# Dilated attention of the last layer: one PSUM bank and one emptying engine per head for the turned probabilities

## The edit

The turned probabilities of head 0, own and far, go to bank 4 and are emptied by VectorE in two copies. Those of head 1 go to bank 5 and are emptied by ScalarE in two copies. TensorE waits, before it turns a head, only for the engine that emptied the same head's bank of the tile before. The semaphores still count two increments for each tile. The orders on the engines stay otherwise as they were.

```diff
             def turn(n, b, qt, h):
                 u = 2 * qt + h
                 pe.wait_ge(divd, n * UN + (u + 1))
-                at_least(pe, ev_dve, n * UN + u)
-                at_least(pe, ev_act, n * UN + u)
+                at_least(pe, ev_dve if h == 0 else ev_act, n * UN + 2 * qt)
                 for k in range(width(qt) // P):
-                    bank, at = (TB, 0) if k == 0 else (TB + 1, k - 1)
-                    mm = nc.tensor.transpose(ps[:, bank, at * P:(at + 1) * P], probs[qt % 2][h][:, k * P:(k + 1) * P], g.ident[:])
+                    mm = nc.tensor.transpose(ps[:, TB + h, k * P:(k + 1) * P], probs[qt % 2][h][:, k * P:(k + 1) * P], g.ident[:])
                 mm.then_inc(tr, 1)
@@ ScalarE
             def copy_turned(n, b, qt, h):
                 act.wait_ge(tr, n * UN + (2 * qt + h + 1))
                 at_least(act, av, n * KT + (qt - 1))
+                nc.scalar.copy(ownT[qt % 2][h][:], ps[:, TB + h, 0:P]).then_inc(ev_act, 1)
                 c0, c1 = halves(qt)[0], halves(qt)[-1] + 1
-                src = ps[:, TB + 1, 0:(c1 - c0) * P].rearrange("p (c r m) -> p c r m", r=STRIDE, m=RES)
+                src = ps[:, TB + h, P:P + (c1 - c0) * P].rearrange("p (c r m) -> p c r m", r=STRIDE, m=RES)
                 nc.scalar.copy(farT[h][:, c0:c1, :, qt, :], src).then_inc(ev_act, 1)
 
             def slot(n, b, i, more):
                 last = before(n, b, i, 1)
                 exp(n, b, i, 0)
-                if last:
-                    copy_turned(*last, 0)
                 exp(n, b, i, 1)
@@ VectorE
             def copy_turned(n, b, qt, h):
                 dve.wait_ge(tr, n * UN + (2 * qt + h + 1))
                 at_least(dve, av, n * KT + (qt - 1))
-                nc.vector.tensor_copy(ownT[qt % 2][h][:], ps[:, TB, 0:P]).then_inc(ev_dve, 1)
+                nc.vector.tensor_copy(ownT[qt % 2][h][:], ps[:, TB + h, 0:P]).then_inc(ev_dve, 1)
+                c0, c1 = halves(qt)[0], halves(qt)[-1] + 1
+                src = ps[:, TB + h, P:P + (c1 - c0) * P].rearrange("p (c r m) -> p c r m", r=STRIDE, m=RES)
+                nc.vector.tensor_copy(farT[h][:, c0:c1, :, qt, :], src).then_inc(ev_dve, 1)
 
             def slot(n, b, i, more):
...
                 largest(n, b, i, 1)
                 inverse(n, b, i, 0)
                 divide(n, b, i, 0)
-                if last:
-                    copy_turned(*last, 1)
                 for j in IN_SLOT[i] if more else []:
```

More of the change, by code:

```diff
@@ L2012, in _ @@
             end = B * PAIRS - 1
-            copy_turned(end, 1, KT - 1, 0)
             copy_turned(end, 1, KT - 1, 1)
@@ L2096, in _ @@
             copy_turned(end, 1, KT - 1, 0)
-            copy_turned(end, 1, KT - 1, 1)
 def route_to_slots(nc, g, layer, r, experts, top, blocks, dispatch, prefetch):
```

## What the kernel has to compute

```python
def _L3_attn_ref(hidden_states, w_q, w_k, w_v, w_o):       # x is (2, 1024, 128), 16 heads of 64
    q, k, v = [(hidden_states @ w).reshape(B, S, H, Dh) for w in (w_q, w_k, w_v)]
    seg = pos // 64; diff = abs(pos[None, :] - pos[:, None])
    allowed = (seg[None, :] == seg[:, None]) | ((diff > 0) & (diff % 4 == 0) & (diff <= 256))
    scores = einsum('bqhd,bkhd->bhqk', q, k) * scaling + where(allowed, 0.0, -inf)
    attn = softmax(scores, axis=-1)
    return einsum('bhqk,bkhd->bqhd', attn, v).reshape(B, S, H * Dh) @ w_o
```

## Baseline

| what | value |
|---|---|
| profiled execution, time | 1760.29 us |
| profiled execution, span | 1758.5 us |
| the attention's turns (L1898), first to last start | 1186.7 to 1632.5 us |
| busy in 1243 to 1299 us of that stage | PE 52.66, DVE 37.76, ACT 34.59 of 56.00 us |
| granted clock in the same stretch | 1.00 |
| VectorE copy from PSUM, 128x128 (L2055) | 288 ns, x256 |
| VectorE copy from PSUM, 128x512 (L2030) | 686 ns, x30 |
| ScalarE copy of far (L1978), 128x128 and 128x256 | 253 and 362 ns, x128 each |

### Profiler output for the unedited kernel

The page is one execution under the profiler, slowest core; times in us unless marked ns, Lnnn a source line. Parts: engine busy times, 40 slices in busy tenths (PEclk is TensorE's granted clock), DMA queues, the critical chain, the costliest instruction groups (busy, mean ns, idle before and its releaser), DMA issues. The chain is left out here.

```text
span 1758.5 us, 29586 instructions
## 1 busy us (share of the span) xinstructions
PE 1299.7 (74%) x9162; PEld 709.3 (40%) x9162; DVE 1204.9 (69%) x2860; ACT 773.1 (44%) x1818; POOL 509.8 (29%) x431
## 2 busy tenths in 40 slices
PE   3378851798556566547759888669999999998987
PEld 2145630436322222312228722235555555555433
DVE  5967786532799999887745487577666666666433
ACT  1035530214333232247833288626666656665232
POOL 1835666030567665316530056410000000000000
PEclk7589985799899899679879999779999999999998
DMA  6161101015322110072225412111100000010100
GB/s 203 56 232 37 31 24 36 25 50 185 127 83 72 72 72 12 32 192 60 63 70 144 121 47 55 32 43 29 29 17 23 21 24 25 16 28 14 42 0 24
DMA packets 105244, 108.49 MB, mean 62 GB/s; under 512 B 16007, under 2 KB 85159, under 8 KB 104423
## 3 DMA queue, kind: packets, MB, share of 16 engines
q1 hardware_dynamic: 97991, 92.76, 17.6%
q0 software_dynamic: 7168, 14.69, 2.9%
HBM read 67.42 MB, written 31.59 MB: 56 GB/s over the span
## 5 line engine op out<-in xcount | busy, mean ns | idle before, releaser
L902 DVE TENSOR_REDUCE negmax<-ps 128x1 f32<-128x1024 f32 (+7 forms) x256 | 184.1, 750 | 68.0 <-PE ps L825 40.3
L868 ACT ACTIVATE probs<-ps,negmax 128x1024 f32<-128x1024 f32 (+7 forms) x256 | 187.7, 739 | 39.0 <-DVE negmax L902 38.5
L1970 ACT ACTIVATE probs<-masked,negmax 128x256 f32<-128x256 f32 (+1 forms) x256 | 143.9, 562 | 135.7 <-DVE negmax L2036 129.0
L1547 POOL TENSOR_TENSOR drive<-du,b_spread 128x1024 f32<-128x1024 f32 x64 | 150.4, 2354 | 143.6 <-DMA b_spread<-b_rows 76.4
L1497 PE MATMUL ps<-read,ident 128*128 128x512 f32 x256 | 128.6, 626 | 49.5 <-DVE read L1573 49.5
L825 PE MATMUL ps<-Q,K 128*128 128x512 bf16 (+3 forms) x384 | 117.6, 363 | 61.4 <-ACT probs L868 42.7
L1569 DVE TENSOR_TENSOR_SCAN state<-ps,drive 128x1024 f32<-128x1024 f32 x64 | 146.3, 2286 | 5.4 <-POOL drive L1547 5.4
L1898 PE MATMUL ps<-ident,probs 128*128 128x128 f32 x640 | 121.5, 288 | 31.0 <-ACT farT L1978 30.5
L1532 ACT ACTIVATE ps<-delta,A 128x1024 f32<-128x1024 f32 x64 | 71.6, 1118 | 163.9 <-DVE state L1569 163.9
L965 POOL MEMSET combT<- 128x2048 bf16 x1 | 1.8, 1804 | 460.4 <-POOLq L1778 460.4
L2036 DVE CUSTOM_DVE_ANT_0 masked<-ps,mask 128x256 f32<-128x256 f32 (+1 forms) x256 | 122.1, 477 | 1.1 <-PE ps L1885 1.1
(11 more groups left out here) (356 smaller groups left out, 2789.2 us busy)
## 6 DMA issues: line engine op xcount, KB each, us to landing
b_spread<-b_rows SPq DMA_DIRECT2D x32, 512.0 KB, 3.5
dispatch<-zero_rows SPq DMA_DIRECT2D x17, 512.0 KB, 8.1
xb<-dispatch SPq DMA_DIRECT2D x34, 256.0 KB, 3.2
results<-yo SPq DMA_DIRECT2D x34, 256.0 KB, 2.4
w<-in_L_w SPq DMA_DIRECT2D x32, 256.0 KB, 3.6
VR<-V SPq DMA_DIRECT2D x256, 32.0 KB, 1.9
qk_parts<-parts SPq DMA_DIRECT2D x8, 384.0 KB, 5.7
Q<-qk_parts SPq DMA_DIRECT2D x48, 64.0 KB
```

The costliest lines, as they stand in the source:

```text
L868: nc.scalar.activation(probs[:, u % PR, jt * P:T], src, ACT.Exp, bias=negmax[:, u % PR:u % PR + 1], accum_out=total[:, u % PR:u % PR + 1]) ...
L902: nc.vector.tensor_reduce(negmax[:, u % PR:u % PR + 1], src, AX.X, ALU.max, negate=True).then_inc(mx, 1)
L1547: nc.gpsimd.tensor_tensor(drive[:, n % 2, k, :], t.du[:, k, b * T:(b + 1) * T], bsp[:, n % RING, :], ALU.mult).then_inc(drived, 1)
L1970: nc.scalar.activation(probs[qt % 2][h][:, 0:m], masked[h][:, 0:m], ACT.Exp, bias=negmax[:, u:u + 1], scale=-1.0, accum_out=total[:, u:u + ...
```

## Expected

The prediction took TensorE, in program order, to bound this stage. Its one gain, 0.19 us for each of 44 waits, made 8 us: 1760.95 - 8 = 1753 us, range 1748.5 to 1758.5 us.

## On the chip

Faster: a run takes 0.91% less time than it did.

In ten runs the kernel after took 1742.20 to 1752.54 us, median 1745.51 us; the kernel before, run beside it on the same chip, had a median of 1763.15 us. The ratio is 0.9909, with a 95% interval of 0.9891 to 0.9927: 0.9% faster, about 16 us by the ratio and 17.6 us between the two medians.

The account below looks back on a forecast made before the run.

Parts of the forecast that it names:

- Which wait goes: TensorE's turn of head 1, slots without a projection: waits for ScalarE's far copy behind an exponential, 30.5 us; the change removes it.
- all 44 of the profile's waits: Head 1's turn waiting for ScalarE's far copy: about 44 waits of 0.7 us, only in slots without a projection.
- What it gains in slots without a projection: Next tile's scores start at 1406.27, not 1406.46: 0.19 us for each of 44 waits, 8 us.
- The new wait: Before the next scores: VectorE's far copy delays head 1's largest by 0.20 us; the other 22 us stay as waiting on VectorE.
- What it gains in slots with a projection: Slots 0 to 5: the projection fills TensorE's queue, head 1's turn finds its operands ready, and the time is the same.
- Whether the later largest does harm in wide slots: Wide slots with a projection: far copy about 0.33 us, head 1's largest at 1420.42 instead of 1420.09, time the same.
- slack of 0.2 us: Wide slots with a projection: head 1's largest ready at 1420.42, scores start at 1420.68, so 0.2 us stays.

## Afterwards

### Why the prediction was right in direction and half the size

The main cause of the gain is the end of one wait. Before, TensorE could turn head 1 only when ScalarE had emptied head 0's far part, and that copy stood behind ScalarE's first exponential, although its data were ready before it. With that copy moved ahead of the exponential and nothing else changed, the kernel took 1739.64 us against 1762.46 for the kernel before, more than the whole gain of the change. And in the changed kernel, with a copy of the same width put back at the old place, the time was 1747.28 us while nothing waited for it and 1774.87 us when the turn waited for it.

- **Which wait goes.** The prediction said that head 1's turn waits for the far copy behind the exponential. Right: the three times just given show it. But it counted all 44 of the profile's waits as waits in slots without a projection. Eight of them, 0.21 to 0.23 us each, stood in slots with one; the other 36 sum to 28.7 of the 30.5 us.
- **What it gains in slots without a projection.** The forecast was 0.19 us for each of 44 waits, 8 us, because VectorE's added far copy delays the next largest and takes back the rest. Measured: 0.23 and 0.21 us in slots 6 and 7, 6.5 us over 15 rounds, and 1.1 us in the last round without its slot 1: 7.6 us. The new wait is there too, 0.30 us of idle TensorE ahead of the scores in such a slot; the profile after puts 11.4 us on it in all, where the prediction left 22. In the kernel before with only ScalarE's order changed, so with no far copy on VectorE, these slots are 0.17 and 0.15 us shorter still.
- **What it gains in slots with a projection.** This is the step that failed. The prediction said that the projection fills TensorE's queue, so the turn finds its operands ready, and that the time is the same. Slots 2 to 4 became 0.12 to 0.26 us shorter each, 7.1 us over 15 rounds. The turn there had begun 0.12 us after the far copy's end, just as in the slots where the profile showed a wait, and the modelled end of the projection hid it. With the wait put back through an idle copy these slots returned to 3.15 to 3.45 us. Only in slots 0, 1 and 5 did the length stay, as forecast: 2.81, 4.56 and 5.02 us in an ordinary round before and after. The trace of before held another sign that was not read: in the last round slots 3 and 4 have no projection and still took 3.39 us each, as with one. What bounded them could not be the projection. After the change they take 3.25 and 3.28 us with a projection. The kernel with only ScalarE's order changed, which has no far copy on VectorE, takes the same with a projection and 2.88 us without, so there it is TensorE's own work.
- **Whether the later largest does harm in wide slots.** The prediction said that it would not. These slots became shorter, not longer, but the slack of 0.2 us that was forecast is not there: the scores start 0.11 us after the largest is ready (1385.60 and 1385.71), since the turn moved forward too. In every second round slot 2 takes 3.18 us, and always 3.03 where VectorE has no far copy, so some harm is likely there.
- **The last 1.4 us.** In the profiled run before, slot 1 of the last round took 5.02 us, after the change 3.65. The granted clock was 0.58 in 1605.6 to 1608.5 us before, and after the change it did not fall in this stage. Most of the difference is that fall, since with the old rule of waits in the changed kernel, and no fall in the last round, the slot took 3.82 us. This was in no term of the sum.

The sum of the trace: 7.6 us without projections, 7.1 us in slots 2 to 4, 1.4 us where the clock had fallen and 0.2 us elsewhere are the 16.3 us by which the stage is shorter.

### What to carry to other kernels

Where an in-order engine stands behind a wait with several conditions, compare its start with the end of each condition: the same small distance from one of them (here 0.12 us) shows the wait even where a modelled matmul end covers it and the bracket names another engine. It does not show what the wait costs: slot 0 has the same distance and gained nothing. Compare slots with and without the work that is said to bound them before calling that work the bound. And before moving work between engines, look at where the released operation stands in its engine's order: here moving one ScalarE copy ahead of an exponential gave 22.8 us, the exchange of banks and copies about 16.

### What the runs showed of the hardware

TensorE's granted clock fell to half within this stage in the profiled runs of the three slower kernels: once in the kernel before, twice with the old rule of waits in the kernel after, five times with the turn waiting for the idle copy. It did not fall in the kernel after, with the idle copy alone, or with only ScalarE's order changed. The fall in the kernel before:

```profile
1602.00:1605.60 3.60, 2.30 (x32) 1.19 (x32) 2.89 (x15) 2.19 (x9) 0.00 (x0) 1.00 0.22 57
1605.60:1608.50 2.90, 2.65 (x27) 1.49 (x29) 1.58 (x10) 1.18 (x5) 0.00 (x0) 0.58 0.14 35
...
1611.00:1615.00 4.00, 2.98 (x42) 1.61 (x50) 2.64 (x11) 2.47 (x8) 0.00 (x0) 1.00 0.00 0
```

Each fall began in slot 7 or in the slot 0 behind it, once TensorE had gone through the slots without a projection, where it waits most. The lowest level seen is 0.50, 1.2 of 2.4 GHz, and readings between are stretches with both. There the group of four score matmuls took 0.80 us instead of 0.49, and a slot with a projection 5.0 us instead of 2.8. The Trainium skill, in "TensorE: Matmul & The Clock Gate", section "Part 1: The HAM clock gate (the "warmup" mystery)", states that the gate passes either half or all of the pulses, set by how busy TensorE has been; these windows agree, with 0.50 at the lowest and 1.00 at the highest. A fall makes a wait cost more than its length: the turn's wait for the added ScalarE copy cost 27.6 us in the timed runs. In the profiled runs the stage took 455.0 us with that wait and 428.1 without: 0.7 to 0.9 us in an ordinary round, some 12 us over 15 rounds, and most of the rest where the clock fell. Why the falls strike some rounds and spare others with the same waits stays open.

No run tried a bank for each head with both engines reading it. The Trainium skill's "PSUM — Partial Sum Buffer", section "PSUM bank collisions raise a hardware error", says that two engines must not access one bank in the same partitions at once, reads included. No run here shows it; it is why the bank for each head was not separated from the engine for each head.
